# A two-layer preact conv kernel: two output channels per pointwise product, sums parted by rounding

## The chip, the cores and the metric

The kernel runs on one core of a Trainium2 chip. The metric is the device time of one execution in microseconds; before the change it is 2742.99 us, the median of three executions (2741.64 to 2746.07).

## What is computed

The input is 16 images of 512 channels and 64 x 64 pixels in float32. Layer 0: x is group-normalized, each pixel's vector is compared with 512 dictionary rows, and the row of the highest cosine replaces it where that cosine is over -0.25 (distance under 0.625); elsewhere the normalized vector stays. The result is added to x. Layer 1: a second group norm, then signs, a depthwise 3 x 3 convolution with sign weights, batch norm, signs, a pointwise 512 x 512 product with sign weights, batch norm, and again the addition to x.

```python
x = x + _L0_conv_ref(_gn(x), L0_conv_negative_dict)
# in it: sim = einsum('bchw,nc->bnhw', f_norm, d_norm); dist = (1 - sim) / 2
#        replace where min(dist) < 0.625 by negative_dict[argmin(dist)]
x = x + _L1_conv_ref(_gn(x), ...)
# in it: conv3x3_depthwise(sign(x), sign(w_dw)); batchnorm; conv1x1(sign(.), sign(w_pw)); batchnorm
```

## The kernel before

Channels lie on the partitions in four chunks (KC = 4), an image is eight blocks of 512 pixels (NB = 8), and a block is worked through in four steps (NT = 4), one for 128 pixels. Step s of image p does layer 0 of image p and, beside it, layer 1 of the image before; 17 x 32 steps in all, so the last 32 do layer 1 of the last image alone. Every engine has its own program written out in this order of steps, and semaphores tie them together. Tables by step (UNITS, PRODUCTS, BIASES, STATS) say which step does what.

Layer 0 of block g: ScalarE writes the normalized chunk g_ring (norm_chunk, L503), its half-precision part g_hi (high, L511) and the squares sq_ring (square, L516), one chunk a step and one block ahead. GpSimd writes the rest g_lo (low, L394), adds the squares (add_squares, L387) and issues four indirect gathers of the chosen rows (gather, L427). TensorE does 12 products a step into sim (L901 to L903), and once a block the norms (L887: ones times squares into four columns of misc), the mask kept spread over the partitions (L914), and once a step the transposes of the gathered rows into back (L925). VectorE finds the maximum (top, L716) and its place (where, L721), makes the choice in four small operations (choose, L729 to L735: q_min, taken, kept, row_at), merges (keep, L743) and adds to X (residual, L751). sq_ring and g_ring have two slots each, so ScalarE's square of a chunk waits for GpSimd's addition, and norm_chunk for GpSimd's g_lo.

Layer 1 goes by units: unit i is chunk i % 4 of rows u = i // 4 in both halves of the image, 16 a image, one every second step. Two pixels (upper and lower half of the image) share a depthwise product: ScalarE writes both sign maps (signs, L541), GpSimd packs them as upper x 128 + lower (pack, L417, with copies L413 and L416), TensorE sums nine taps into dwp (L945). Then VectorE parts them: round_lower (L758) and take_lower_off (L764), and ScalarE takes the signs (mids, L553). Of four units TensorE makes 8 pointwise outputs of four products each (pointwise, L957), and VectorE adds each to X (finish, L773). GpSimd adds the bias (L403). SP's queue stores and loads X and streams x_next for the next statistics (bn_stats, L648). neg_mean (L784) is the mean that the signs of an image need before its first unit.

```python
v.tensor_scalar(lower[:, i % 2], dwp[i % 2][:], ROUND, ROUND, ALU.add, ALU.subtract)
v.tensor_tensor(dwp[i % 2][:], dwp[i % 2][:], lower[:, i % 2], ALU.subtract)
```

These two lines are how VectorE parts a packed sum before the change: adding and taking off 1.5 x 2^23 rounds to a whole number.

## Time and profile before

| | |
|---|---|
| median of three executions | 2742.99 us |
| the profiled execution, its own time | 2744.24 us |
| its span | 2742.4 us |
| mean granted TensorE clock | 0.999 |
| busy: TensorE, VectorE, GpSimd, ScalarE | 2656.1, 2472.9, 2194.0, 2101.0 us |
| chain of waits by engine | PE 84%, DVE 6%, issue 3%, POOL 3%, DMA 2%, ACT 2% |

The chain of waits goes back from the last instruction and gives each piece of the span to the engine that ended it. PE is TensorE, PEld its weight loads, DVE VectorE, ACT ScalarE, POOL GpSimd. A matmul's duration holds its latency, so two that follow each other overlap, and what one costs is read from start to start. In a timeline "xN" merges N instructions of one kind, and the brackets give the idle time of the engine before the row and who ended it.

### The profile page before, as it was taken

The numbers are of one execution on the slowest core, as the hardware profiler recorded it, in microseconds if no ns is written. First come the engines' busy times: TensorE is split into PE (matmuls) and PEld (weight loads), VectorE is DVE, ScalarE is ACT, GpSimd is POOL, SyncE is SP. The second block draws the span as 40 slices with busy tenths as digits, with TensorE's granted clock in tenths as the row PEclk, the third lists the DMA queues.
The fourth block names the chain that finished last, engine by engine and source line by source line (L and its number), as shares of the span: only waits on it lengthen the run. The fifth ranks groups of instructions, "written<-read, shape, count | busy, mean of one in ns | idle before, by whom it ended". The sixth has DMA issues, their size and how long they took to land.

```text
span 2742.4 us, 45760 instructions
## 1 busy us (share of the span) xinstructions
PE 2656.1 (97%) x14192; PEld 1412.1 (51%) x14192; DVE 2472.9 (90%) x5575; ACT 2101.0 (77%) x3270; POOL 2194.0 (80%) x2189
## 2 busy tenths in 40 slices
PE   3989999999999999999999999999999999999989
PEld 1445555555555555555555555555555555555543
DVE  6998999899999999999989999999999989988877
ACT  5777787787878778787777778788787777878765
POOL 2878888788888888888888888887888888888865
PEclk9999999999999999999999999999999999999999
DMA  8344566556656555665665655665665665644334
GB/s 299 97 132 132 202 205 205 198 192 213 214 188 212 200 203 198 221 204 185 215 208 191 227 197 196 205 215 185 215 214 186 210 209 196 206 161 149 122 117 154
DMA packets 244676, 526.29 MB, mean 192 GB/s; under 512 B 22209, under 2 KB 22209, under 8 KB 244418
## 3 DMA queue, kind: packets, MB, share of 16 engines
q1 hardware_dynamic: 201792, 389.07, 39.8%
q0 software_dynamic: 40960, 134.25, 16.5%
q8 instruction: 116, 1.90, 0.3%
q14 instruction: 126, 1.03, 0.1%
q10 hardware_dynamic: 1682, 0.04, 0.0%
HBM read 389.06 MB, written 135.27 MB: 191 GB/s over the span
## 4 chain that ended last, share of the span: by engine, by line
PE 84%; DVE 6%; issue 3%; POOL 3%; DMA 2%; ACT 2%; SPq 0%; ACTq 0%; DVEq 0%; POOLq 0%
PE dwp L945 16%; PE pwp L957 15%; PE sim L901 14%; PE sim L903 14%; PE sim L902 14%; PE back L925 7%; PE misc L887 3%; DMA x_next<-in_x 2%; POOL rows L427 1%; DVE bn L648 1%; PE misc L914 1%; DVE X L773 1%; DVE X L751 1%; POOL g_lo L394 1%; DVE back L743 1%
## 5 line engine op out<-in xcount | busy, mean ns | idle before, releaser
L901 PE MATMUL sim<-dT_hi,g_hi 128*128 128x512 f16 x2048 | 776.1, 379 | 18.5 <-POOL g_lo L394 13.3
L903 PE MATMUL sim<-dT_hi,g_lo 128*128 128x512 f16 x2048 | 776.6, 379 | 0.0
L902 PE MATMUL sim<-dT_lo,g_hi 128*128 128x512 f16 x2048 | 776.5, 379 | 0.0
L516 ACT ACTIVATE sq_ring<-X,aff_q 128x512 f32<-128x512 f32 x512 | 411.9, 805 | 455.0 <-POOL sq_sum L387 455.0
L394 POOL TENSOR_TENSOR g_lo<-g_ring,g_hi 128x512 f16<-128x512 f32 x512 | 594.6, 1161 | 203.8 <-ACT g_hi L511 201.2
L427 POOL DMA_INDIRECT rows<-table,row_at x512 | 494.0, 965 | 254.3 <-DVE row_at L735 119.2
L945 PE MATMUL dwp<-plane,diag 128*128 128x512 bf16 x2304 | 547.3, 382 | 7.7 <-POOL plane L417 6.3
L716 DVE MAX8 tops<-sim 128x8 f32<-128x512 f32 x512 | 354.9, 693 | 149.4 <-PE sim L903 148.8
L957 PE MATMUL pwp<-mid,pw 128*128 128x512 fp8e4 x2048 | 483.8, 379 | 0.4 <-ACT mid L553 0.4
L503 ACT ACTIVATE g_ring<-X,aff_g 128x512 f32<-128x512 f32 x512 | 411.5, 804 | 79.0 <-POOL g_lo L394 77.3
L523 ACT ACTIVATE g_sel<-X,aff 128x512 f32<-128x512 f32 x512 | 411.1, 803 | 20.4 <-DVE back L743 20.0
L743 DVE COPY_PREDICATED back<-misc,g_sel 128x512 f32<-128x512 int32 x512 | 350.9, 685 | 15.7 <-PE back L925 7.0
L773 DVE SCALAR_TENSOR_TENSOR X<-pwp,bn_i,X 128x512 f32<-128x512 f32 x512 | 358.9, 739 | 6.5 <-PE pwp L957 4.2
L721 DVE FIND_INDEX8 top_at<-tops,sim 128x8 uint32<-128x512 f32 x512 | 353.3, 690 | 0.0
L945 PEld LDWEIGHTS dwp<-plane,diag 128*128 128x128 fp8e4 x2304 | 223.5, 97 | 234.8 <-POOL plane L417 7.8
L751 DVE SCALAR_TENSOR_TENSOR X<-back,X 128x512 f32<-128x512 f32 x512 | 343.8, 672 | 0.2
L901 PEld LDWEIGHTS sim<-dT_hi,g_hi 128*128 128x128 f16 x2048 | 213.1, 104 | 246.0 <-issue 21.6
L541 ACT ACTIVATE halves<-X,neg_mean 128x512 bf16<-128x512 f32 (+5 forms) x512 | 338.4, 709 | 0.0
L417 POOL TENSOR_TENSOR plane<-halves 128x512 bf16<-128x512 bf16 (+2 forms) x256 | 296.8, 1159 | 47.8 <-ACT halves L541 37.5
L648 DVE BATCH_NORM_STATS2 bn<-x_next 128x6 f32<-128x512 f32 x448 | 308.3, 688 | 23.8 <-DMA x_next<-in_x 23.2
L387 POOL TENSOR_TENSOR sq_sum<-sq_sum,sq_ring 128x512 f32<-128x512 f32 x256 | 325.4, 1271 | 1.1 <-ACT sq_ring L516 0.9
L903 PEld LDWEIGHTS sim<-dT_hi,g_lo 128*128 128x128 f16 x2048 | 200.0, 98 | 242.6 <-issue 1.0
(92 smaller groups left out, 3354.3 us busy)
## 6 DMA issues: line engine op xcount, KB each, us to landing
x_next<-in_x SPq DMA_DIRECT2D x448, 256.0 KB, 5.8
X<-in_x SPq DMA_DIRECT2D x96, 1024.0 KB, 6.8
out<-X SPq DMA_DIRECT2D x96, 1024.0 KB, 6.1
X<-in_x SPq DMA_DIRECT2D x64, 512.0 KB, 5.8
out<-X SPq DMA_DIRECT2D x64, 512.0 KB, 3.5
rows<-table,row_at POOLq DMA_INDIRECT x512, 5.6
rows<-in_L_conv_negative_dict SPq DMA_DIRECT2D x1, 1024.0 KB, 6.0
X<-in_L_conv_w_pw SPq DMA_DIRECT2D x1, 1024.0 KB, 8.9
```

The costliest lines, as they stand in the source:

```text
L394: pool.tensor_tensor(g_lo[:, g % 2, k], g_ring[:, k % 2], g_hi[:, g % 2, k], ALU.subtract).then_inc(lo_ok, 1)
L427: pool.indirect_dma_start(rows[:, g % 2, t, :], None, table[:, :], bass.IndirectOffsetOnAxis(row_at[:, g % 2, t:t + 1], 0)).then_inc(gathe ...
L503: a.activation(g_ring[:, k % 2], X[:, slot(g), k, px(b)], ACT.Identity, bias=aff_g[:, slot(g), 1, k:k + 1], scale=aff_g[:, slot(g), 0, k:k ...
L516: a.activation(sq_ring[:, k % 2], X[:, slot(g), k, block_px(g)], ACT.Square, bias=aff_q[:, slot(g), 1, k:k + 1], scale=aff_q[:, slot(g), 0 ...
L523: a.activation(g_sel[:, k % 2], X[:, slot(g), k, block_px(g)], ACT.Identity, bias=aff[:, slot(g), 1, k:k + 1], scale=aff[:, slot(g), 0, k: ...
L743: v.copy_predicated(back[:], misc[:].bitcast(I32), g_sel[:, k % 2]).then_inc(sel_ok, 1)
L773: v.scalar_tensor_tensor(xv, pwp[m % 2][:], bn_i[:, 1, n:n + 1], xv, ALU.mult, ALU.add).then_inc(out_ok, 1)
L901: t_.matmul(sim[t % 2][:], g_h, dT_hi[:, k], start=(k == 0), stop=False)
L902: t_.matmul(sim[t % 2][:], g_h, dT_lo[:, k], start=False, stop=False)
L903: last = t_.matmul(sim[t % 2][:], g_l, dT_hi[:, k], start=False, stop=(k == KC - 1))
L945: last = t_.matmul(dwp[i % 2][:], diag[:, k, tap], plane[:, k, dy:dy + ROWS, dx:dx + W], start=(tap == 0), stop=(tap == 8))
L957: last = t_.matmul(pwp[m % 2][:], pw[:, k, n * P:(n + 1) * P], mid[:, u % 2, k, m // KC], start=(k == 0), stop=(k == KC - 1))
```

## The change

- **Pointwise.** Weights of two output channel chunks go into one fp16 tensor, sign_a + sign_b / 1024, so a product of four matmuls gives both; there are 4 such pairs for four units in place of 8 outputs. VectorE rounds the sum to whole numbers into `whole` (split_pair); TensorE subtracts `whole` from the PSUM bank by a matmul with minus the identity (take_whole_off), and VectorE adds `whole` (add_first) and the rest (add_second) to X. The rounding point of a channel (round_at) is worked out at the start, since the parity of a sum decides how halves go.
- **Depthwise.** The lower sum is now written by ScalarE as fp8 in units of 2^-9, whose write rounds it (round_lower on ScalarE), and TensorE takes it off by a matmul (take_lower_off on TensorE).
- **Norms.** Four transposes of the summed squares into misc, and a sum along the free axis on VectorE (take_norm).
- **Choice.** Three operations in place of four; the zero row of the table moves to its end.
- Small tensors of the start now live in sq_sum; stores wait on two semaphores.

Not shown in the diff: renamed setup operands, the two constants minus16 and minus_units of GpSimd, the semaphores, and SP's waits.

```diff
+UNIT = 2.0 ** -9
 ROUND = 1.5 * 2 ** 23
+PACK = 1024.0
...
-        return STEPS * (q + 1) + 9 + 2 * KC * (u + 1) + m // 2 * 2
+        return STEPS * (q + 1) + 9 + 2 * KC * (u + 1) + 2 * m
     if q < NI - 1:
-        return STEPS * NI + 8 + m // 4
-    return STEPS * NI + 9 + KC * (u + 1) + m // 2
+        return STEPS * NI + 8 + m
+    return STEPS * NI + 9 + KC * (u + 1) + m
+
+
+def first_add_step(q, u, m):
+
+    step = product_step(q, u, m)
+    return step + (3 if step < STEPS * NI + 8 and m % 2 == 0 else 1)
...
+SPLITS = by_step((product_step(*pair) + 1, pair) for pair in PAIRS)
+FIRST_ADDS = by_step((first_add_step(*pair), pair) for pair in PAIRS)
+SECOND_ADDS = by_step((product_step(*pair) + 2, pair) for pair in PAIRS)
...
+        pw = sb("pw", [P, KC, 2, P], FP16)
...
-                pool.wait_ge(pick, 4 * g + 4)
+                pool.wait_ge(pick, 3 * g + 3)
...
+            def round_lower(q, i):
+
+                act.wait_ge(dw_ok, q * CS + i + 1)
+                a.activation(lower[:, i % 2], dwp[i % 2][:], ACT.Copy, scale=UNIT,
+                             saturate=False).then_inc(lower_ok, 1)
...
+                for q, i in UNITS.get(step - 1, []):
+                    round_lower(q, i)
...
+            v.tensor_scalar(bn_packed[:], bn_i[:, 1, :], PACK, None, ALU.mult)
+            v.scalar_tensor_tensor(pw[:].rearrange("p k j c -> p (k j) c"), sign_pairs[:, :, 1], 1.0 / PACK,
+                                   sign_pairs[:, :, 0], ALU.mult, ALU.add)
+            v.tensor_tensor(sign_products, sign_pairs[:, :, 1], sign_pairs[:, :, 0],
+                            ALU.mult).then_inc(overlap_in, 1)
+
+            def rounding_points():
+
+                dve.wait_ge(overlap_mm, 1)
+                then(v.tensor_scalar(overlap, pwp[0][:, 0:2], 0.5, None, ALU.mult))
+                then(v.tensor_scalar(nearest, overlap, ROUND, ROUND, ALU.add, ALU.subtract))
+                then(v.tensor_tensor(odd_half, overlap, nearest, ALU.subtract))
+                then(v.scalar_tensor_tensor(odd, odd_half, 4.0, odd_half, ALU.mult, ALU.mult))
+                v.tensor_scalar(round_at[:], odd, ROUND, None, ALU.add).then_inc(weights_ok, 1)
...
-                v.tensor_copy(n2[:, g % 2], misc[:, 0:NT]).then_inc(norm_used, 1)
+                v.reduce_sum(n2[:, g % 2], misc[:].rearrange("p (t c) -> p t c", t=NT), AX.X).then_inc(norm_used, 1)
...
-                dve.wait_ge(pick, 4 * g + 1)
-                v.scalar_tensor_tensor(taken[:], q_min[:], Q_FACTOR, n2[:, s], ALU.mult,
-                                       ALU.is_lt).then_inc(pick, 1)
-                dve.wait_ge(pick, 4 * g + 2)
-                v.tensor_scalar(kept[:, s], taken[:], -1.0, 1.0, ALU.mult, ALU.add).then_inc(pick, 1)
-                v.scalar_tensor_tensor(row_at[:, s], top_at[:, s, :, 0], 1.0, taken[:], ALU.add,
-                                       ALU.mult).then_inc(pick, 1)
+                dve.wait_ge(pick, 3 * g + 1)
+                v.scalar_tensor_tensor(kept[:, s], q_min[:], Q_FACTOR, n2[:, s], ALU.mult,
+                                       ALU.is_ge).then_inc(pick, 1)
+                dve.wait_ge(pick, 3 * g + 2)
+                v.scalar_tensor_tensor(row_at[:, s], kept[:, s], float(ND), top_at[:, s, :, 0], ALU.mult,
+                                       ALU.max).then_inc(pick, 1)
...
-            def round_lower(q, i):
-
-                dve.wait_ge(dw_ok, q * CS + i + 1)
-                at_least(dve, mid_ok, 2 * (q * CS + i - 1))
-                v.tensor_scalar(lower[:, i % 2], dwp[i % 2][:], ROUND, ROUND, ALU.add,
-                                ALU.subtract).then_inc(lower_ok, 1)
-
-            def take_lower_off(q, i):
-
-                dve.wait_ge(lower_ok, q * CS + i + 1)
-                v.tensor_tensor(dwp[i % 2][:], dwp[i % 2][:], lower[:, i % 2],
-                                ALU.subtract).then_inc(upper_ok, 1)
-
-            def finish(q, u, m):
-
-                n = m % KC
-                dve.wait_ge(pw_ok, 2 * CS * q + 2 * KC * u + m + 1)
-                dve.wait_ge(bias_ok, q * CS + KC * u + n + 1)
-                xv = X[:, q % 2, n, px(u + m // KC * NU)]
-                v.scalar_tensor_tensor(xv, pwp[m % 2][:], bn_i[:, 1, n:n + 1], xv, ALU.mult,
-                                       ALU.add).then_inc(out_ok, 1)
+            def split_pair(q, u, m):
+
+                n, j = q * CS + KC * u + m, m % 2
+                dve.wait_ge(pw_ok, n + 1)
+                at_least(dve, first_ok, n - 1)
+                at_least(dve, rest_ok, n - 1)
+                v.tensor_scalar(whole[:, j], pwp[j][:], round_at[:, j:j + 1], round_at[:, j:j + 1], ALU.add,
+                                ALU.subtract).then_inc(whole_ok, 1)
+
+            def add_first(q, u, m):
+
+                n, k = q * CS + KC * u + m, 2 * (m % 2)
+                dve.wait_ge(whole_ok, n + 1)
+                dve.wait_ge(bias_ok, q * CS + KC * u + k + 1)
+                xv = X[:, q % 2, k, px(u + m // 2 * NU)]
+                v.scalar_tensor_tensor(xv, whole[:, m % 2], bn_i[:, 1, k:k + 1], xv, ALU.mult,
+                                       ALU.add).then_inc(first_ok, 1)
+
+            def add_second(q, u, m):
+
+                n, k = q * CS + KC * u + m, 2 * (m % 2) + 1
+                dve.wait_ge(rest_ok, n + 1)
+                dve.wait_ge(bias_ok, q * CS + KC * u + k + 1)
+                xv = X[:, q % 2, k, px(u + m // 2 * NU)]
+                v.scalar_tensor_tensor(xv, pwp[m % 2][:], bn_packed[:, k:k + 1], xv, ALU.mult,
+                                       ALU.add).then_inc(second_ok, 1)
...
-                for q, i in UNITS.get(step - 1, []):
-                    round_lower(q, i)
-                for q, u, m in PRODUCTS.get(step - 1, []):
-                    finish(q, u, m)
-                for q, i in UNITS.get(step - 1, []):
-                    take_lower_off(q, i)
+                for q, u, m in SPLITS.get(step, []):
+                    split_pair(q, u, m)
+                for q, u, m in SECOND_ADDS.get(step, []):
+                    add_second(q, u, m)
...
                     keep(*returned(step))
                 if g < BLOCKS:
                     where(g, t)
+                for q, u, m in FIRST_ADDS.get(step, [])[:1]:
+                    add_first(q, u, m)
                 if returned(step):
                     residual(*returned(step))
+                for q, u, m in FIRST_ADDS.get(step, [])[1:]:
+                    add_first(q, u, m)
                 if after == 3:
...
-                    last = t_.matmul(misc[:, t:t + 1], sq_sum[:, g % 2, t * P:(t + 1) * P], ones[:],
-                                     start=True, stop=True)
+                    last = t_.transpose(misc[:, t * P:(t + 1) * P], sq_sum[:, g % 2, t * P:(t + 1) * P],
+                                        ident[:])
...
+                pe.wait_ge(lower_ok, q * CS + i + 1)
+                t_.matmul(dwp[i % 2][:], minus_units[:], lower[:, i % 2], start=False, stop=True,
+                          skip_group_check=True).then_inc(upper_ok, 1)
+
             def pointwise(q, u, m):
 
-                n = m % KC
+                n, j = q * CS + KC * u + m, m % 2
                 if m == 0:
                     pe.wait_ge(mid_ok, 2 * (q * CS + KC * (u + 1)))
-                pe.wait_ge(out_ok, 2 * CS * q + 2 * KC * u + m + 1)
+                at_least(pe, second_ok, n - 1)
                 for k in range(KC):
-                    last = t_.matmul(pwp[m % 2][:], pw[:, k, n * P:(n + 1) * P],
-                                     mid[:, u % 2, k, m // KC], start=(k == 0), stop=(k == KC - 1))
+                    last = t_.matmul(pwp[j][:], pw[:, k, j], mid[:, u % 2, k, m // 2], start=(k == 0),
+                                     stop=(k == KC - 1))
                 last.then_inc(pw_ok, 1)
 
+            def take_whole_off(q, u, m):
+                pe.wait_ge(whole_ok, q * CS + KC * u + m + 1)
+                t_.matmul(pwp[m % 2][:], minus16[:], whole[:, m % 2], start=False, stop=True,
+                          skip_group_check=True).then_inc(rest_ok, 1)
...
+                    take_lower_off(q, i)
+                for q, u, m in SPLITS.get(step, []):
+                    take_whole_off(q, u, m)
```

ScalarE, in a block with both layers, from the third step to the fourth. Before:

```order
L503 ACTIVATE g_ring<-X,aff_g 128x512
L553 ACTIVATE mid<-lower,bn_b,bn_i 128x512
L553 ACTIVATE mid<-dwp,bn_b,bn_upper 128x512
L523 ACTIVATE g_sel<-X,aff 128x512
L511 ACTIVATE g_hi<-g_ring 128x512
L516 ACTIVATE sq_ring<-X,aff_q 128x512
L541 ACTIVATE halves<-X,neg_mean 128x512 x2
L503 ACTIVATE g_ring<-X,aff_g 128x512
```

And now:

```order
L536 ACTIVATE g_ring<-X,aff_g 128x512
L592 ACTIVATE mid<-lower,bn_b,bn_lower 128x512
L592 ACTIVATE mid<-dwp,bn_b,bn_upper 128x512
L556 ACTIVATE g_sel<-X,aff 128x512
L544 ACTIVATE g_hi<-g_ring 128x512
L549 ACTIVATE sq_ring<-X,aff_q 128x512
L574 ACTIVATE halves<-X,neg_mean 128x512 x2
L584 ACTIVATE lower<-dwp 128x512
L536 ACTIVATE g_ring<-X,aff_g 128x512
```

The write of `lower` has come in between the sign maps (halves) and the next g_ring, in every odd step.

VectorE, the fourth step of a block and the beginning of the next. Before:

```order
L758 TENSOR_SCALAR lower<-dwp 128x512
L764 TENSOR_TENSOR dwp<-dwp,lower 128x512
L711 COPY n<-misc 128x4
L716 MAX tops<-sim 128x8
L743 COPY_PREDICATED back<-misc,g_sel 128x512
L721 MAX_INDEX top_at<-tops,sim 128x8
L751 SCALAR_TENSOR_TENSOR X,x_sums<-back,X 128x512
L729 SCALAR_TENSOR_TENSOR q_min<-tops 128x4
L731 SCALAR_TENSOR_TENSOR taken<-q_min,n 128x4
L734 TENSOR_SCALAR kept<-taken 128x4
L735 SCALAR_TENSOR_TENSOR row_at<-top_at,taken 128x4
L648 BN_STATS bn<-x_next 128x6
```

And now, from the choice of such a step through the first step of the next block:

```order
L784 SCALAR_TENSOR_TENSOR q_min<-tops 128x4
L786 SCALAR_TENSOR_TENSOR kept<-q_min,n 128x4
L789 SCALAR_TENSOR_TENSOR row_at<-kept,top_at 128x4
L703 BN_STATS bn<-x_next 128x6
L814 TENSOR_SCALAR whole<-pwp,round_at 128x512
L771 MAX tops<-sim 128x8
L797 COPY_PREDICATED back<-misc,g_sel 128x512
L776 MAX_INDEX top_at<-tops,sim 128x8
L823 SCALAR_TENSOR_TENSOR X<-whole,bn_i,X 128x512
L805 SCALAR_TENSOR_TENSOR X,x_sums<-back,X 128x512
L823 SCALAR_TENSOR_TENSOR X<-whole,bn_i,X 128x512
L703 BN_STATS bn<-x_next 128x6
```

Both additions that read `whole` stand in the first step of a block, on either side of the residual; the parting of the depthwise sum is gone from this queue.

## Rows read from the trace of the kernel before

**Rows 1.** Busy time by engine, 200 to 2500 us; columns in the first line.

```profile
core 0: us, PE busy (x) PEld busy (x) DVE busy (x) ACT busy (x) POOL busy (x), PEclk, DMA share, GB/s
200.00:2500.00 2300.00, 2285.74 (x12277) 1222.67 (x12276) 2116.27 (x4800) 1806.07 (x2799) 1902.10 (x1891) 1.00 0.59 199
```

**Rows 2.** Timeline of GpSimd, 1401 to 1423 us: start, us, engine, line, [idle before].

```profile
1401.08 1.02 POOL L427 DMA_INDIRECT rows<-table,row_at  x1 [1.60 <-DVE row_at L735]
...
1408.47 1.26 POOL L387 TENSOR_TENSOR sq_sum<-sq_sum,sq_ring 128x512 f32<-128x512 f32 x1
...
1414.02 1.16 POOL L394 TENSOR_TENSOR g_lo<-g_ring,g_hi 128x512 f16<-128x512 f32 x1 [0.73 <-ACT g_hi L511]
...
1417.88 1.16 POOL L394 TENSOR_TENSOR g_lo<-g_ring,g_hi 128x512 f16<-128x512 f32 x1 [0.37 <-ACT g_hi L511]
...
1419.36 1.16 POOL L417 TENSOR_TENSOR plane<-halves 128x512 bf16<-128x512 bf16 x1
```

**Rows 3.** Timeline of ScalarE, 1409 to 1418.5 us.

```profile
1409.76 0.81 ACT L516 ACTIVATE sq_ring<-X,aff_q 128x512 f32<-128x512 f32 x1 [4.40 <-POOL sq_sum L387]
...
1411.89 0.76 ACT L553 ACTIVATE mid<-dwp,bn_b,bn_upper 128x512 fp8e4<-128x512 f32 x1
...
1413.26 0.62 ACT L511 ACTIVATE g_hi<-g_ring 128x512 f16<-128x512 f32 x1
1413.78 0.80 ACT L516 ACTIVATE sq_ring<-X,aff_q 128x512 f32<-128x512 f32 x1
...
1417.12 0.61 ACT L511 ACTIVATE g_hi<-g_ring 128x512 f16<-128x512 f32 x1
```

**Rows 4.** Groups of instructions, shapes apart: count, busy us, mean ns, idle before.

```profile
L394 POOL TENSOR_TENSOR g_lo<-g_ring,g_hi 128x512 f16<-128x512 f32 x512 | 594.6, 1161 | 203.8 <-ACT g_hi L511 201.2
...
L427 POOL DMA_INDIRECT rows<-table,row_at x512 | 494.0, 965 | 254.3 <-DVE row_at L735 119.2 <-issue 105.8 <-ACT g_hi L511 28.6
...
L764 DVE TENSOR_TENSOR dwp<-dwp,lower 128x512 f32<-128x512 f32 x256 | 178.9, 699 | 8.4
L758 DVE TENSOR_SCALAR lower<-dwp 128x512 bf16<-128x512 f32 x256 | 172.6, 674 | 20.0 <-PE dwp L945 19.9
...
L486 ACT ACTIVATE dT_hi<-sim 128x512 f16<-128x512 f32 x4 | 2.4, 597 | 6.9 <-PE sim L864 6.9
```

**Rows 5.** Timeline of TensorE, 1401.5 to 1409 us, then 1415 to 1416.5.

```profile
1401.80 0.60 PE L925 MATMUL back<-ident,rows 128*128 128x128 f32 x4
1402.24 2.13 PE L945 MATMUL dwp<-plane,diag 128*128 128x512 bf16 x9
1404.20 0.38 PE L901 MATMUL sim<-dT_hi,g_hi 128*128 128x512 f16 x1
...
1407.23 1.89 PE L957 MATMUL pwp<-mid,pw 128*128 128x512 fp8e4 x8
1408.96 0.38 PE L901 MATMUL sim<-dT_hi,g_hi 128*128 128x512 f16 x1
...
1415.38 0.95 PE L887 MATMUL misc<-ones,sq_sum 128*128 128x1 f32 x8
...
1416.19 0.38 PE L901 MATMUL sim<-dT_hi,g_hi 128*128 128x512 f16 x1
```

**Rows 6.** Waits: engine, what waits, for whom, us in total, times, longest.

```profile
ACT plane L537 <- DVE neg_mean L784: 22.3, 15, 4.8
```

**Rows 7.** Timeline of GpSimd and VectorE, 1068.9 to 1071.2 us.

```profile
1069.23 1.16 POOL L417 TENSOR_TENSOR plane<-halves 128x512 bf16<-128x512 bf16 x1
...
1069.78 0.63 DVE L729 SCALAR_TENSOR_TENSOR q_min<-tops 128x4 f32<-128x4 f32 x1
...
1071.14 1.02 POOL L427 DMA_INDIRECT rows<-table,row_at  x1 [0.75 <-DVE row_at L735]
```

**Rows 8.** Timeline of VectorE at the start, of TensorE at the end.

```profile
28.65 14.33 DVE L648 BATCH_NORM_STATS2 bn<-X 128x6 f32<-128x512 f32 x24
...
2668.61 2.14 PE L945 MATMUL dwp<-plane,diag 128*128 128x512 bf16 x9 [2.57 <-POOL plane L417]
...
2724.36 2.13 PE L945 MATMUL dwp<-plane,diag 128*128 128x512 bf16 x9
```

122 lines of the change are left out of this document (75 added, 47 removed).

## The prediction

> **What bounds the kernel now.** I read four views in this order: the busy time of the long even stretch, the costs by line, then one block of four steps on TensorE, GpSimd and ScalarE side by side. The stretch from 200 to 2500 us shows TensorE busy for 2285.7 of 2300 us at full granted clock, VectorE for 2116, GpSimd for 1902 and ScalarE for 1806 [rows 1]. So TensorE is the bound, with under 1% of slack, and the first question is what it would need after the change. The second is which engine stops the block next, because TensorE is not far ahead of a loop that the busy shares hide.
>
> That loop is GpSimd with ScalarE. In the block that begins at 1401 GpSimd starts to issue four gathers, then works on to the end of its last pack at 1420.52 [rows 2]: 19.4 us. In it two idle gaps, 0.73 and 0.37 us, stand in front of g_lo and both wait for ScalarE's g_hi. ScalarE in turn stood still until GpSimd's third addition of squares had ended (4.40 us in front of 1409.76) and then ran without a gap up to the g_hi of the fourth chunk at 1417.12 [rows 3]. So from the first gather to the last pack there is no slack at all: 8.7 us of GpSimd, then 8.1 us of ScalarE (1409.76 to 1417.88, with GpSimd's other work beside it), then 2.6 us of GpSimd. Only the gap between the last pack and the next gather is slack. In front of the 512 gather issues GpSimd idles for 254.3 us [rows 4]; 384 of these gaps are the 0.30 us between the issues of one block, 115 us, which leaves 139 us in front of 128 first issues. About 8 of it lies in the last block, so it is 131 / 127 = 1.03 us for each block. 120 of the 128 blocks, 15 images, carry both layers.
>
> **The change, part by part.**
>
> *TensorE.* A 512-column product costs 0.216 us from start to start (the eight pointwise ones: 1408.96 - 1407.23 = 1.73) [rows 5]. 1024 of the 2048 pointwise products go; 256 subtractions of the lower sum and 256 of the whole part come in, each one product of 512 columns. Net -512 x 0.216 = -110.6 us. The norms of a block take 0.81 us now (1415.38 to 1416.19); as four transposes they should cost what the four transposes of back cost, 1402.24 - 1401.80 = 0.44 [rows 5]: -0.35 x 128 = -45 us. TensorE alone could be 155 us shorter. By the block: 48 products of sim 10.4 us, four returns of back 1.8, two depthwise sums 3.9, the pointwise products 3.5, norms 0.8 and the mask 0.2 are 20.5 us now, and 19.3 then.
>
> *VectorE.* It loses round_lower (172.6 us) and take_lower_off (178.9 us) [rows 4], and gets 256 roundings of the packed product. Those read 512 elements of PSUM as round_lower does, so 0.674 us each, 173 us. The additions to X stay 512. take_norm now sums 512 PSUM elements in place of copying 4: between nothing and 0.674 us x 128 more; I take the upper end, +66 us after the 0.16 us copy is taken off. One choice operation of some 0.2 us goes, -26. Net about -140 us of 2473. Per block VectorE then needs 17.8 us and is not the bound. The addition of the first channel reads both its tensors from SBUF; no large instruction of the trace does. Its cost is bounded by 0.67 us (as one with PSUM) and by twice that. Even twice, 2 x 0.67 more in a block leaves VectorE at 19.1 us, under the 20 us of the loop below.
>
> *ScalarE.* It gets 256 Copy operations from PSUM to fp8. dT_hi, a Copy of the same size from PSUM, takes 0.597 us [rows 4]; back to back the next starts 0.52 us after a g_hi (1413.26, 1413.78) [rows 3]. I take 0.52; the other end is 0.76, the mid that writes fp8 with a bias [rows 3]. The Copy stands right behind signs of an odd step. In the second step of a block that place is covered: ScalarE has 4.40 us to wait there anyway. In the fourth it lies between sq_ring (1413.78) and g_hi (1417.12), on the path without a gap. So the last g_lo, the last pack and the next gather move by 0.52 us in seven of eight blocks. In the block in which the sign maps of a new image begin, ScalarE waits for neg_mean instead: 22.3 us in 15 waits, 4.8 of them in the last image, so 1.25 each [rows 6]. It takes the 0.52 and, with TensorE and VectorE ahead, the rest of the wait can go too. Sum: +0.52 x 7 x 15 = +55 us, and -0.6 x 14 or so = -9 us.
>
> *The gap before the gather.* TensorE now has time in hand, so row_at comes earlier. Counting from the last g_lo of a block, TensorE needs 15.6 us to the end of that block's products (its 19.3 us, less the nine products that don't need this g_lo, 1.94, and less what stands behind the products in the fourth step, 1.75), VectorE some 3.3 us more to row_at (four operations of 512 elements at some 0.65 us, 0.6 for the choice), together 18.9 us. GpSimd is ready for the gather 20 + 1.45 us after that same g_lo. So the wait for row_at should shrink from 1.03 us to what the issue itself needs. There is a floor, and it has a second part: at 1069.78 q_min, four elements a partition with both inputs in SBUF, took 0.63 us and ended when GpSimd's pack did (1069.23 + 1.16 = 1070.39), as an operation of four elements does not need that long; two more operations and row_at follow, and the gather came 0.75 us after the pack [rows 7]. The floor is thus 0.15 us if the three operations fall into GpSimd's idle time, 0.6 if they are caught by the pack; I take 0.3, nearer to the first, since by the count above they fall 2.5 us before the pack's end. 119 blocks x -0.73 = -87 us; with the two ends -105 and -51.
>
> *The large additions against GpSimd.* The same trace row says that a VectorE operation with two SBUF inputs and a GpSimd operation exclude each other. The change has 256 such operations of 512 elements. In all images but the last they stand in the first step of a block, behind FIND_INDEX8 and behind the residual, that is some 2.7 and 4.1 us after the last g_lo. GpSimd's four gather issues, 4 x 0.965 + 3 x 0.30 = 4.8 us [rows 4], then run from about 1.7 to 6.5 us after it. So they meet the issues and no operation of GpSimd on tensors, and cost it nothing as long as an issue does not need what the addition holds. The trace has no two-input operation during an issue. The bounds: nothing, or a full 0.7 us for each of two additions a block. I take nothing. The Trainium skill (SBUF — State Buffer, section Who interferes with whom) says that a VectorE instruction with two SBUF inputs contends with a GpSimd instruction that reads SBUF; for the first half of that, q_min agrees. It says of descriptor generation that such an instruction seems not to stop it (inferred there). By the first rule taken strictly the sum would be that of the fourth case below; by the second it stays.
>
> *Start and end.* Two 1024-element operations and three small ones are put in front of VectorE's statistics of the first image, which run without a gap (24 in 14.33 us, 0.60 each) [rows 8]: 4 x 0.60 + 0.2 = +2.6 us. At the end, the depthwise sums of the last image start at 2668.61 and the sixteenth at 2724.36, 3.7 us apart on average [rows 8]. TensorE now waits in each for ScalarE's sign of the upper sum, which waits for TensorE's own subtraction: 1.96 depthwise + 0.87 + 0.22 + 0.2 of handing over + 0.76 + 0.1 = 4.1 us, 15 times, +6 us; the last products and additions +1, the steps before it -1. Sum of both: +9 us.
>
> **The sum.** 2744.2 (the profiled execution) - 87 - 9 + 55 + 9 = 2712 us; the median of the runs shown is 1.2 us lower, so 2711 us. TensorE goes from 99% to about 96% busy. Its own 155 us are lost almost whole, for they uncover the loop of GpSimd and ScalarE, and the change lengthens that loop.
>
> **The rivals.** *Second case, no gain.* row_at keeps being caught by GpSimd's pack, and some blocks keep a wait of another kind: the floor is 0.75 us as in [rows 7], so -0.28 x 119 = -33 in place of -87, and without the 9 of neg_mean: 2744 - 33 + 55 + 9 = 2775 at worst; with half of it caught 2749. For it: the 0.75 us stand in many blocks now. Against it: there TensorE sets the time, so row_at is late. *Third case, the loop gives way.* If the copy finds room and the gaps shrink further, TensorE's floor decides: 2744 - 155 + 9 = 2598 us, and blocks of 19.3 us. Against it: the 19.4 us without slack of [rows 2] are already more than 19.3. *Fourth case, slower.* The large additions hold up the gather issues, or slide behind them to the g_lo that follows: from the point at which one of two a block costs GpSimd 0.7 us, that is 0.7 x 120 = +84 us and 2795; with both, 2880 us. For it: q_min shows the exclusion. Against it: the place of the additions.
>
> **How the numbers follow.** First case 0.56, its own range 2690 to 2746 (floor of the gap, 0.52 or 0.76 us for the copy in part). Second 0.18, third 0.12, fourth 0.14. Leaving out the fourth and most of the third gives 2655 to 2768, where the lower end allows for a copy that is partly hidden. 0.2% is 5.5 us, which is about what a measurement can tell here: below 2737.5 lie 0.53 of the first case and the third, 0.65; within it 0.12; above 0.23.
>
> **What would show it.** Right: gather to last pack grows from 19.4 to about 19.9 us, the idle time in front of g_lo from 204 to some 260 us, that in front of the gathers falls under 180; TensorE shows waits for g_lo in most blocks; q_min mostly under 0.2 us. Wrong: blocks under 19.6 us; additions of the first channel of over 1.3 us, or gather issues of over 1.0 us (the fourth case); TensorE waiting for lower or whole rather than g_lo, which would be a chain that I count as having 1 us or more in hand.

## The result: slower, by x_next behind SyncE's stores

The changed kernel takes 2803.5 us, the median of its runs (2799.3 to 2806.7), beside 2743.9 for the kernel before on the same chip: a ratio of 1.022 (95% interval 1.020 to 1.023), so it is slower, and by some 2%. The prediction was 2711, in a range of 2655 to 2768. The profiled execution has a span of 2797.6 us, 55.2 above the one before (2742.4).

Where these 55.2 us lie can be read from GpSimd's gathers alone. The first one comes 1.1 us later (69.9 for 68.8). From there to the first gather of the last block it is 2614.3 us in place of 2573.1, +41.2. After it come 113.4 us in place of 100.6, +12.8 (rounded, +55.1).

The busy times of the same stretch as in [rows 1] moved as predicted: TensorE 2163 of 2300 us for 2286, that is 94%, with VectorE at 2045, ScalarE at 1880 and GpSimd at 1893.

```profile
200.00:2500.00 2300.00, 2163.00 (x11203) 1105.28 (x11201) 2045.24 (x4394) 1879.83 (x2967) 1893.43 (x1853) 0.99 0.61 196
```

So TensorE got its time free, and the kernel is slower all the same. The groups of instructions, in the columns of [rows 4], show what the added operations cost, and where engines now stand idle:

```profile
L425 POOL TENSOR_TENSOR g_lo<-g_ring,g_hi 128x512 f16<-128x512 f32 x512 | 594.8, 1162 | 256.3 <-ACT g_hi L544 253.8
L458 POOL DMA_INDIRECT rows<-table,row_at x512 | 508.3, 993 | 228.0 <-issue 112.3 <-DVE row_at L789 100.4 <-PE dwp L1007 5.2
L703 DVE BATCH_NORM_STATS2 bn<-x_next 128x6 f32<-128x512 f32 x448 | 307.6, 687 | 89.5 <-DMA x_next<-in_x 89.5
L823 DVE SCALAR_TENSOR_TENSOR X<-whole,bn_i,X 128x512 f32<-128x512 f16 x256 | 237.6, 929 | 0.0
L814 DVE TENSOR_SCALAR whole<-pwp,round_at 128x512 f16<-128x512 f32 x256 | 204.0, 797 | 40.5 <-PE pwp L1024 40.5
L584 ACT ACTIVATE lower<-dwp 128x512 fp8e4<-128x512 f32 x256 | 149.0, 582 | 50.0 <-PE dwp L1007 49.9
```

The idle time in front of g_lo is 256 us, as forecast (204 to some 260). That in front of the gathers is 228 and not under 180. And a wait stands there that the prediction never names: VectorE's group statistics (bn) wait 89.5 us for x_next, the next image's pixels that SyncE streams in; before it was 23.2. The chain that ended last, in order of time (start, length, what), has x_next's transfers among its longest pieces, once or twice in each image from 2 to 14, and in eight of these also one of VectorE's first additions:

```profile
392.31 9.00 DMA x_next<-in_x
415.94 7.65 DMA x_next<-in_x
437.81 2.25 DVE X L823
```

The first of these, on SyncE's queue (SPq; out<-X is a store, X<-in_x a load) and on VectorE:

```profile
391.34 0.40 SPq L357 DMA_DIRECT2D out<-X  x1
391.78 0.48 SPq L341 DMA_DIRECT2D X<-in_x  x1
392.31 1.91 SPq L347 DMA_DIRECT2D x_next<-in_x  x2
```

```profile
390.58 0.73 DVE L823 SCALAR_TENSOR_TENSOR X<-whole,bn_i,X 128x512 f32<-128x512 f16 x1
...
401.33 0.69 DVE L703 BATCH_NORM_STATS2 bn<-x_next 128x6 f32<-128x512 f32 x1 [4.78 <-DMA x_next<-in_x]
...
410.96 0.17 DVE L789 SCALAR_TENSOR_TENSOR row_at<-kept,top_at 128x4 uint32<-128x4 bf16 x1
```

SyncE's store at 391.34 goes out when the addition of 390.58 has ended (391.31). A load of X follows, and behind both come two x_next transfers; the first lands 9 us after its issue. VectorE stands idle for 4.78 us, row_at is late, and GpSimd's next gather comes at 411.92 after 3.16 us of idle time. The queue's own waits (engine, who waits, for whom, total, times, longest) name the order: in total 578 us of waiting for the two additions (L832 the second, L823 the first) stand in front of stores, and x_next is queued behind. Such waits do harm only where x_next is due; the kernel before has more of them, 1262 us.

```profile
SPq L347 <- DVE bn L703: 1791.7, 417, 72.5
SPq L356 <- DVE X L832: 317.1, 147, 21.3
SPq L357 <- DVE X L823: 261.0, 28, 10.6
```

From the gathers' starts and the ends of the last packs, for the eight blocks of an image (means over images 2 to 14, us), with two of the experiments beside:

```
block            0     1     2     3     4     5     6     7    sum
gather to pack
 before        20.81 19.54 19.18 19.44 19.54 19.45 19.42 19.45 156.8
 changed       19.90 20.39 19.91 20.28 20.39 20.32 20.17 20.06 161.4
 stream_first  19.83 20.39 19.65 19.91 20.46 20.31 20.06 19.97 160.6
idle from the pack to the next gather
 before         0.73  0.71  0.98  1.76  2.41  0.48  0.92  0.75   8.7
 changed        0.15  0.15  3.39  1.38  1.52  0.22  0.15  0.15   7.1
 stream_first   0.15  0.15  0.17  0.50  1.45  0.20  0.15  0.15   2.9
```

In five blocks the idle time fell to 0.15 or 0.22 us, the floor that the prediction had bounded with 0.15 to 0.6. Blocks 2, 3 and 4 spoil it, block 2 most; the gap of block 4 stays at 1.45 us in stream_first, where x_next is no longer late, so that one is not x_next's.

A second thing stands in block 2. When VectorE is late, TensorE runs out of work, and its granted clock, 1.00 in nearly all the rest, falls to 0.50. In the block above TensorE was idle for 2.34 us up to 402.79, and from 403.0 to 406.4 the clock was at half: two products that follow each other started 0.43 us apart in place of 0.22. There are nine such stretches of 3.4 or 6.8 us in the changed kernel between 200 and 2500 us, 41 us in all, each in a block 2; stream_first has none there and the kernel before one, of 3.4 us. So part of what x_next costs may come by way of the clock; no run tells how much.

So the first question for the runs was what makes x_next late.

### The profile page after: what moved, and what is told of

Same layout as the page of the kernel before. It is cut to its first block, busy times and chain, and to the rows that moved or that the text cites. A ratio compares the mean times of both kernels' runs of the same rounds, so it can differ in the third digit from the quotient of the medians.

```text
span 2797.6 us, 43771 instructions
## 1 busy us (share of the span) xinstructions
PE 2554.5 (91%) x13176; PEld 1298.4 (46%) x13176; DVE 2424.1 (87%) x5199; ACT 2224.9 (80%) x3526; POOL 2224.6 (80%) x2191
## 3 DMA queue, kind: packets, MB, share of 16 engines
q14 instruction: 126, 1.03, 0.1%
## 4 chain that ended last, share of the span: by engine, by line
DVE 20%; POOL 19%; issue 19%; ACT 18%; PE 16%; DMA 7%; ACTq 0%; SPq 0%; DVEq 0%; POOLq 0%
DMA x_next<-in_x 7%; POOL rows L458 6%; POOL g_lo L425 6%; PE dwp L1007 5%; ACT g_ring L536 4%; POOL sq_sum L418 4%; DVE X L805 3%; ACT mid L592 3%; ACT halves L574 3%; ACT g_hi L544 3%; DVE X L823 3%; DVE bn L703 3%; DVE back L797 2%; PE sim L963 2%; DVE tops L771 2%
## 5 line engine op out<-in xcount | busy, mean ns | idle before, releaser
L458 POOL DMA_INDIRECT rows<-table,row_at x512 | 508.3, 993 | 228.0 <-issue 112.3
L771 DVE MAX8 tops<-sim 128x8 f32<-128x512 f32 x512 | 355.2, 694 | 140.9 <-PE sim L965 137.1
L556 ACT ACTIVATE g_sel<-X,aff 128x512 f32<-128x512 f32 x512 | 411.7, 804 | 2.4 <-DVE back L797 2.2
L703 DVE BATCH_NORM_STATS2 bn<-x_next 128x6 f32<-128x512 f32 x448 | 307.6, 687 | 89.5 <-DMA x_next<-in_x 89.5
L797 DVE COPY_PREDICATED back<-misc,g_sel 128x512 f32<-128x512 int32 x512 | 350.8, 685 | 20.0 <-PE back L987 10.8
L987 PE MATMUL back<-ident,rows 128*128 128x128 f32 x2048 | 311.5, 275 | 39.1 <-DVE X L805 36.9
L1007 PEld LDWEIGHTS dwp<-plane,diag 128*128 128x128 fp8e4 x2304 | 217.1, 97 | 274.7 <-POOL plane L448 34.4
L963 PEld LDWEIGHTS sim<-dT_hi,g_hi 128*128 128x128 f16 x2048 | 203.6, 99 | 285.3 <-issue 75.6
L544 ACT ACTIVATE g_hi<-g_ring 128x512 f16<-128x512 f32 x512 | 316.7, 619 | 0.4
```

What stands on the lines that cost most here:

```text
L458: pool.indirect_dma_start(rows[:, g % 2, t, :], None, table[:, :], bass.IndirectOffsetOnAxis(row_at[:, g % 2, t:t + 1], 0)).then_inc(gathe ...
L556: a.activation(g_sel[:, k % 2], X[:, slot(g), k, block_px(g)], ACT.Identity, bias=aff[:, slot(g), 1, k:k + 1], scale=aff[:, slot(g), 0, k: ...
L963: t_.matmul(sim[t % 2][:], g_h, dT_hi[:, k], start=(k == 0), stop=False)
L1007: last = t_.matmul(dwp[i % 2][:], diag[:, k, tap], plane[:, k, dy:dy + ROWS, dx:dx + W], start=(tap == 0), stop=(tap == 8))
```

## Experiments: x_next and the order of transfers

**no_stream** leaves out all but the first two x_next transfers.

```diff
-                if p > 2 or n > 1:
-                    sp.wait_ge(stat_bn, p * NB * KC + n - 1)
+                if p > 2 or n > 1:
+                    return
```

> The changed kernel with only the first two of the 448 transfers of x_next; the statistics of images 2 to 15 are taken of what lies there, so the norms of these images are not the reference's. Neither wait nor traffic of x_next is left. Theory A: all of the loss in these blocks goes: eight blocks take the loop of GpSimd and ScalarE, 161.4 us, and 0.15 us in front of each gather, 162.6 us, so 2710 to 2725 us. Rival B: at least half of the 5.9 us of an image stays: 2755 to 2800 us.

Measured 2739.4 us, ratio 0.9985 (0.9975 to 0.9995), between the two ranges. Block 2 takes 19.8 us from gather to gather, for 23.3. So x_next, its wait and its traffic together, cost the changed kernel 64 us.

**stores_early** puts stores and loads one step earlier (`+ 3` to `+ 2` in the table of `ready`).

> The changed kernel with its stores, and so the loads behind them, one step earlier in SP's order (ready at the product's step + 2 in place of + 3), so that a load no longer starts in the first step of a block, where the four gathers run. Theory A (transfers): the two blocks in eight that lose time do so because VectorE's statistics wait for x_next, which stands behind a store and a load of 1 MB and beside the gathers. It expects the waits for x_next to fall from 89 us to under 30, the period of eight blocks from 168.5 to 163 to 165 us and the time to 2720 to 2760 us. Rival B (VectorE's own order): row_at is late in these blocks because of VectorE's work (statistics, the rounding, the first addition), and the waits for x_next only fill time that is lost anyway: 2790 to 2810 us.

Measured 2948.4 us, 1.075 (1.073 to 1.078); both numbers missed. VectorE's waits for x_next grew to 197.9 us, and SyncE waited 1074.7 us for the second addition in place of 317.1. A store issued before its additions are done blocks the queue for what stands behind it: the 28 x_next transfers for which VectorE waited were issued 10.8 us on average after their half of the buffer was free. TensorE's clock was at half for 219 us of this run, so here too part of the loss may come by way of the clock.

**stream_first** swaps the order inside a step.

```diff
 for step in range(TOTAL):
+    for p, n in STATS.get(step + 1, []):
+        if p > 1:
+            stream(p, n)
     for q, b, i in stores.get(step, []):
...
-    for p, n in STATS.get(step + 1, []):
-        if p > 1:
-            stream(p, n)
```

> The changed kernel, with one thing moved: in each step SyncE issues the step's x_next transfers before the step's store and load of X instead of behind them. Theory A1 (x_next is late because SyncE stands in front of it, waiting for VectorE's second addition): the VectorE waits for x_next fall from 89 us to under 30, blocks 2 to 4 of an image lose 1.5 to 3 us each, total 2755 to 2775. Theory A2 (x_next is late because the 1 MB load of X and the store fill the DMA engines at the same time, in whatever order they are issued): most x_next transfers are still caught by the load issued a step before them; waits over 60 us, total 2790 to 2805.

Measured 2738.3 us, 0.998 (0.997 to 0.999): more than A1 promised, and as fast as with no x_next at all.

What the swap does can be read from the 22 transfers of x_next for which VectorE waits over 0.3 us in the changed kernel, followed through four runs (means in us; the half of the buffer is free when the statistics that read it last have ended):

```
                      free to issue   issue to landing   VectorE's wait
changed                    4.8              8.8               4.1
stream_first               0.03             2.7               0
before                     2.3              6.7               0.6
before_stores_later        0.03             3.1               0
```

The transfer is issued 4.8 us sooner and, ahead of the store and the load in place of behind them, lands 6.1 us faster. In stream_first there are 9.3 us from the free buffer to the use. Either part alone (4.8 + 2.7, or 8.8) would by these means have fitted into them, so theory A2 is wrong in that the order is not indifferent, but the time beside the 1 MB load has its share in the lateness.

VectorE waits 10.2 us for x_next in all; row_at is on time, and the idle time in front of the gathers is 176.4 us, under the 180 of the prediction.

**before_stores_later** and **before_later_stream_first** are the kernel before, with the changed kernel's places for stores and loads (`+ 1` to `+ 3`), and then with the swap as well.

> The kernel before, with its stores and loads of X two steps later, in the very steps in which the changed kernel has them (stores in the third step of a block, 1 MB loads in the first, with the four gathers); nothing else. Theory A (the new place of these transfers is by itself what makes x_next late): VectorE waits for x_next over 50 us where the kernel before has nearly none, 2775 to 2800. Rival B (the place is harmless; only the longer chain of the changed kernel, whose second addition ends late, makes SyncE wait): 2740 to 2755, x_next waits under 20 us.

> The kernel before with its stores and loads two steps later (before_stores_later, 2731.5) and with the x_next transfers of a step issued ahead of its store and load, as stream_first has them. Theory (x_next is not late in the kernel before, so its order gains nothing there, and the change by itself costs some 7 us in this order of transfers): 2727 to 2736. Rival (the order of issue helps whatever kernel it is in): 2700 to 2720, and the change would cost 20 to 40 us by itself.

Measured 2731.5 (0.995, 0.993 to 0.997) and 2732.0 (0.997, 0.995 to 0.998). The first is under both of its ranges, the second in that of its theory. Theory A of the first fell: the new place of the transfers is harmless there; it takes away even the 23.2 us that VectorE waited for x_next. The kernel before adds to X once, directly behind its product, so its stores find their additions done and SyncE stands in front of nothing: 302 us of waiting for them, in 31 waits, where the kernel before has 1262 in 160. Nothing is left for the swap to gain. With both kernels in the better order of transfers, the change costs 2738.3 - 2732.0 = 6 us (4 us by the two ratios, whose intervals overlap: 0.9981 and 0.9967). So of its 60 us, some 54 are the queue's.

## Experiments: the loop, and what VectorE's first addition does in it

**dw_on_dve** gives the parting of the depthwise sums back to VectorE, as in the two lines of the kernel before.

> The changed kernel with the parting of the depthwise sums back on VectorE (rounding and subtraction, lower as fp8 whole numbers); the pairs of output channels, the transposed norms and the shorter choice stay. Theory of the loop: ScalarE's write of lower costs 0.52 us in the fourth step of seven blocks of eight; without it gather to last pack is 19.5 us again. VectorE has 2 x 1.37 us more a block. If the loop were all, 2799 - 55 - 8 (the end of the program) = 2736 us. If VectorE is loaded too high by this (19.2 us a block and waits for x_next on top), the late row_at eats it: 2780 to 2830 us.

Measured 3096.1 us, 1.127 (1.124 to 1.130), far above both numbers. Gather to pack took 19.8 us in blocks 3 to 7, for 20.2 on average in the changed kernel and 19.5 before, so about half of the lengthening went with the write of lower. But VectorE is then busy for 2202 of the 2300 us from 200 to 2500, and GpSimd's waits for row_at are 315 us. Two more things stand in this trace, and the run doesn't part them from the load: 22 of VectorE's first additions take over 2.5 us, up to 8.41 (more on these below), and TensorE's clock is at half for 377 us. That VectorE has too much to do is thus not shown to be the whole cause of the 293 us over the changed kernel.

**act_order** moves ScalarE's write of lower and the sign maps (together `unit_work`) in the fourth step (`late`) behind g_hi, in this order; the gathered row g_sel stood ahead of g_hi already; **order_stream_first** adds the swap, **order_no_stream** leaves x_next out.

```diff
-                for q, i in UNITS.get(step + 1, []):
-                    if i:
-                        signs(q, i)
-                for q, i in UNITS.get(step - 1, []):
-                    round_lower(q, i)
+                late = t == NT - 1 and g + 1 < BLOCKS
+                if not late:
+                    unit_work(step)
...
                     high(g + 1, t)
+                    if late:
+                        unit_work(step)
                     square(g + 1, t)
```

> The changed kernel, where ScalarE in the fourth step of a block does g_ring, g_sel and g_hi first, then the write of lower, then the sign maps. Theory of the loop: GpSimd's second wait for g_hi (0.84 us a block) goes, gather to last pack falls from 20.2 to about 19.4 us in most blocks, so -0.8 x 100 = -80 us, less where TensorE then waits 1 us for lower: 2730 to 2760 us. Rival: other waits (x_next, row_at) hold the blocks, and less than 20 us come: 2780 to 2800 us.

> The changed kernel with ScalarE's order in the fourth step of a block changed (gathered row, sign maps and the write of lower behind g_hi, as in act_order) and with only the first two x_next transfers, so that the statistics of images 2 to 15 are taken from what lies in that buffer. Theory A (with x_next out of the way the loop of GpSimd and ScalarE is the bound, and the write of lower stands in it): against no_stream (2739) each of eight blocks loses 0.5 to 0.9 us, 2650 to 2680. Rival B (VectorE or the sign maps are at their limit too, so the time only moves from the loop to other waits): within 15 us of 2739.

> Both edits, ScalarE's new order of act_order and SyncE's new order of stream_first. Theory A1 (x_next stands behind SyncE's wait for the second addition; that is why act_order grew block 2 to 27.8 us): block 2 falls under 23 us and with the shorter loop the total is 2710 to 2740, under both kernels. Theory A2 (DMA bandwidth, order of issue indifferent): block 2 stays over 26 us, total 2805 to 2825.

Measured 2821.5 (1.028, 1.026 to 1.030), 2807.0 (1.022, 1.021 to 1.024) and 2806.5 (1.022, 1.021 to 1.024). In all three, blocks 5 to 7 lost 0.7 to 0.9 us from gather to pack, as the loop theory says. But block 2 took 27.6 to 27.8 us from gather to gather, x_next or not, so the first two missed both of their numbers. The third fell into its rival's (2805 to 2825), but not for the rival's reason: without x_next's traffic the time is the same. I took the sign maps for the cause, which now stood behind ScalarE's wait for TensorE, and tried **lower_last**: stream_first, with the write of lower alone behind g_hi.

> stream_first (2738), with ScalarE's write of lower in the fourth step of a block put behind g_hi, and nothing else: unlike in act_order the sign maps stay where they were, so that GpSimd's plane doesn't wait behind ScalarE's wait for TensorE's depthwise sum. Loop theory (that write is 0.5 us in the loop of GpSimd and ScalarE in seven of eight blocks): the stretch from gather to last pack shrinks by 0.5 us and GpSimd's own waits by as much, 7 x 0.5 x 15 = 52 us at most, 30 at least as row_at then becomes late in some blocks: 2685 to 2710, block 2 stays under 20.5 us. Rival (act_order's loss in block 2 came from the late lower itself, not from the sign maps behind it): block 2 over 24 us, total 2780 to 2810.

Measured 2872.6 us, 1.048 (1.045 to 1.050). Theory and rival both missed: the sign maps were not it. Its timelines of GpSimd and of VectorE in block 2 of an image show what was:

```profile
401.82 0.95 POOL L458 DMA_INDIRECT rows<-table,row_at  x1 [0.30 <-issue]
402.79 1.17 POOL L425 TENSOR_TENSOR g_lo<-g_ring,g_hi 128x512 f16<-128x512 f32 x1
403.91 1.28 POOL L448 TENSOR_TENSOR plane<-halves 128x576 bf16<-128x576 bf16 x1
405.14 1.26 POOL L418 TENSOR_TENSOR sq_sum<-sq_sum,sq_ring 128x512 f32<-128x512 f32 x1
406.37 1.15 POOL L425 TENSOR_TENSOR g_lo<-g_ring,g_hi 128x512 f16<-128x512 f32 x1
407.50 1.22 POOL L434 TENSOR_SCALAR X<-X,bn_b 128x1152 f32<-128x1152 f32 x1
408.70 1.25 POOL L418 TENSOR_TENSOR sq_sum<-sq_ring 128x512 f32<-128x512 f32 x1
```

```profile
400.85 0.73 DVE L828 SCALAR_TENSOR_TENSOR X<-whole,bn_i,X 128x512 f32<-128x512 f16 x1
...
402.11 8.40 DVE L828 SCALAR_TENSOR_TENSOR X<-whole,bn_i,X 128x512 f32<-128x512 f16 x1
```

The same addition, both operands in SBUF, takes 0.73 us and then 8.40. The second began under the fourth gather's issue, and ended 0.56 us after the last of six GpSimd instructions that followed each other without a gap (409.95). Additions of over 2.5 us number 13 in act_order and 13 in order_no_stream, all of them in block 2, and 16 in lower_last, in blocks 1 and 2 (and 22 in dw_on_dve, in the same blocks).

In the changed kernel and stream_first there are none. In their blocks 1 and 2 the addition begins over a microsecond before the fourth issue does. In the later blocks of the changed kernel it often begins about 0.26 us after it, and 29 of the 256 take 1.62 to 2.44 us (an expectation below counts 30 of 255), one of them in the chain above (437.81). The border is sharp: of the additions that begin under a fourth issue, those from 0.26 us after its start on are held and those up to 0.25 us are not, in the changed kernel, stream_first, act_order and lower_last alike. With their 0.73 us the latter are done at about the time at which g_lo starts, 0.97 us after the issue did.

The held additions of the changed kernel stay short of 8.40 us by what follows g_lo: in 28 of the 29 GpSimd goes on from g_lo, without a gap, to a small COPY of plane. The addition gets its turn ahead of it and the COPY takes 0.77 us for its usual 0.29. In the 8.40 us case the pack (a TENSOR_TENSOR) follows g_lo directly. That rule isn't strict: in four cases of lower_last an addition that began under the pack got in ahead of a TENSOR_TENSOR.

While VectorE is held, TensorE runs out of work, and then its clock falls. In the same block of lower_last it was idle for 6.12 us up to 414.28, and from 411.7 on the clock was at half:

```profile
414.28 1.12 PE L992 MATMUL back<-ident,rows 128*128 128x128 f32 x4 [6.12 <-DVE X L810]
415.19 3.77 PE L1012 MATMUL dwp<-plane,diag 128*128 128x512 bf16 x9
```

The nine depthwise products take 3.77 us for 2.13 at full clock [rows 5]. It is at half for 147 us of lower_last.

**lower_last_adds_early** and **first_adds_early** move the two first additions of a step ahead on VectorE, right behind top (L771), where the first gather issues run; the one has lower_last's other edits, the other is the changed kernel with nothing else.

```diff
                     top(g, t)
+                for q, u, m in FIRST_ADDS.get(step, []):
+                    add_first(q, u, m)
...
-                for q, u, m in FIRST_ADDS.get(step, [])[:1]:
-                    add_first(q, u, m)
...
-                for q, u, m in FIRST_ADDS.get(step, [])[1:]:
-                    add_first(q, u, m)
```

> lower_last (2872.6), with the two first additions moved as in first_adds_early. Theory (what spoiled lower_last is VectorE's first addition, held up for up to 8.4 us by GpSimd's instructions behind the gathers): no addition over 2.5 us, blocks 1 and 2 back to 20 to 20.5 us, loop shorter by 0.5 us than in stream_first, total 2690 to 2715. Rival (the late write of lower itself starves TensorE and VectorE, and the long addition is only where it shows): blocks 1 and 2 over 23 us, 2820 or more.

> The changed kernel (SyncE's order as there), with both first additions of a step placed on VectorE right behind the search for the eight highest, in place of one ahead of and one behind the residual; so they begin under the first gather issues and not under the fourth. Theory (GpSimd holds such an addition up when it begins under the last issue, in 30 of 255 cases, 49 us in all, and SyncE's store waits for that addition with x_next behind it): the additions over 1.15 us fall from 30 to under 10, the waits for x_next fall by a half or more since the store is ready 1.5 us sooner, 2750 to 2785. Rival (the long additions cost nothing on the path, and SyncE's wait for the second addition is what counts): 2790 to 2810.

Measured 2713.3 (0.990, 0.989 to 0.992) and 2785.8 (1.017, 1.015 to 1.018). The move alone takes 159 us off lower_last, no addition takes over 1.16 us any more, the clock is at half for 14 us in place of 147, and its blocks take 19.9 to 21.2 us. That settles the cause: the held additions, with the idle time and the low clock that follow them. The changed kernel alone gains 18 us by it, with the waits for x_next at 84.9 us (I had expected half): a store that is ready a little sooner is still ahead of x_next, which for the 22 transfers above is issued 3.7 us after the buffer is free, for 4.8. Now the additions run under the issues, and these get longer:

```profile
L458 POOL DMA_INDIRECT rows<-table,row_at x512 | 524.7, 1025 | 191.2 <-issue 104.7 <-DVE row_at L794 66.0 <-PE dwp L1010 12.5
```

1025 ns of one in lower_last_adds_early, 978 in stream_first, 965 before [rows 4]. The four issues of a block with their gaps take 5.05 us on average, for 4.84 in stream_first.

**first_adds_apart** (stream_first, both at one step behind their product, so that one falls in the third step), **last_on_dve** (stream_first, the last image's depthwise sums parted by VectorE), **all_three** (these two with lower_last) and **adds_early_last_on_dve**:

```diff
-    return step + (3 if step < STEPS * NI + 8 and m % 2 == 0 else 1)
+    return step + 1
```

> stream_first (2738), with each pair's first addition one step behind its product, so one in the third step and one in the first step of a block in place of two in the first, in which the four gathers are issued. Port theory (prediction's fourth case: a VectorE addition with both operands in SBUF holds up a gather's issue; in stream_first 21 issues of 512 take over 1.1 us, where the kernel before has 1): under 8 such issues, 4 to 10 us less, 2728 to 2735. Rival (the issues are long for another reason, or the third step has no room for the addition and row_at or back is late): 2738 to 2760 with the long issues still there or with VectorE waits grown by as much.

> stream_first (2738), with the parting of the depthwise sums of the last image alone (after the last gather) back on VectorE, as in the kernel before. Theory (ScalarE's write of lower and TensorE's subtraction stand in the chain of the last image, 4.27 us a step against 3.7 before): steps fall to 3.7 to 3.8, 6 to 9 us less, 2729 to 2733. Rival (the step is long because VectorE's split and TensorE's subtraction of the pairs take their turn, so VectorE has no room): steps of 4.3 us or more, 2738 to 2750.

> The three edits of lower_last, first_adds_apart and last_on_dve together, over stream_first. If each is right by its theory the gains add up, but for what row_at's floor takes: 2670 to 2695, under both kernels by over 2%. If the rivals hold, it is no faster than the best of the three.

> lower_last_adds_early, with the parting of the last image's depthwise sums on VectorE (as in last_on_dve, which was 7.5 us under stream_first). If the terms add up: 7 us under lower_last_adds_early, 2683 to 2708, and at or under all_three (2703). Rival (the first additions' new place makes row_at late in most blocks): over 2715.

Measured 2724.3 (0.994, 0.992 to 0.996), 2730.8 (0.996, 0.995 to 0.998), 2703.0 (0.986, 0.984 to 0.988) and 2704.6 (0.986, 0.985 to 0.988). The first gained more and the third less than expected. In first_adds_apart 14 issues still take over 1.1 us (I had said under 8), and 113 additions are held up by some 0.9 us each, 106 of them by GpSimd's addition of squares in the third step. The gain of 14 us is more than the shorter issues explain (0.3 us an image), and I can't name all of it. last_on_dve brings the last image's depthwise steps from 4.3 to 3.5 us. The last two are 1.4% under the kernel before, and 1.0% under before_stores_later (2731.5), the kernel before with the better place for its stores. In all_three, where no addition takes over 2.5 us, the write of lower behind g_hi is worth 14 us, if the other two edits add up (2724.3 less the 7.5 of last_on_dve is 2716.8, against 2703.0), where in lower_last it cost 134; what differs for it is the place of VectorE's first additions.

## Why the prediction was wrong

Point by point, against its own steps. Where x_next distorts the changed kernel, stream_first is the cleaner measure.

- **TensorE is freed, and the loop of GpSimd and ScalarE sets the block: right.** The write of lower took 582 ns of one, 0.5 us back to back. Gather to pack grew in blocks 1 to 7 by 0.5 to 0.9 us, 4.7 an image in stream_first, for 7 x 0.52 = 3.6 predicted.
- **neg_mean: right.** Block 0 went from 20.81 to 19.83 us where 0.6 less was forecast.
- **"So the wait for row_at should shrink from 1.03 us to what the issue itself needs": the step that failed.** It counts TensorE's and VectorE's work to row_at and no transfer. In stream_first the idle time fell by 5.8 us in images 2 to 14, and by 80 us over images 1 to 15, close to the 87 of the prediction. In the changed kernel it fell by 1.6 an image and 27 us in all, since block 2 above all waits for x_next. The diff showed it: a store had to wait for two additions (first_ok and second_ok), the second two steps behind its product and the first of every other pair three, where one addition a step behind it had done before. I costed SyncE's queue at nothing and didn't name what stands behind its waits. That is the 64 us of no_stream, and the whole of the miss in sign: without them the kernel is level with the one before (2739.4 or 2738.3).
- **"So they meet the issues and no operation of GpSimd on tensors, and cost it nothing": wrong in part.** They met the issues, and the issues got longer (993 ns for 965, 14 us in sum). Of the additions 28 also ran on behind g_lo. In stream_first the issues take 7 us more in sum than before, and first_adds_apart gained 14 us by moving half of the additions, so the price there is small and not nothing. The fourth case's 84 us did not come; in lower_last such a loss came, and larger.
- **VectorE's parts.** The rounding of the packed product takes 797 ns and not 674, the first addition 929 on average with 0.73 as its plain length, which lies within the bounds given.
- **The end: mis-sized.** I took +6.4 us; it was +12.8. The depthwise steps of the last image went to 4.27 us, for 4.1 predicted (+8.7 in place of +6). The stretch from the last block's gather to the first of them got 1 us shorter, as forecast. What is left, 5 us, is the last pairs: TensorE waits for VectorE's second addition and VectorE for TensorE's subtraction in turn, 2.6 us for each pair, where I had put +1.

```profile
2779.03 1.04 PE L1024 MATMUL pwp<-mid,pw 128*128 128x512 fp8e4 x4 [1.13 <-DVE X L832]
...
2781.72 1.02 PE L1024 MATMUL pwp<-mid,pw 128*128 128x512 fp8e4 x4 [1.22 <-DVE X L832]
```

The sum with these sizes, against the profiled span: first gather +1.4, first gather to last block -24.0, after it +15.3, that is -7.3, which is stream_first's span of 2735.1. So even without x_next's delay the gain would have been 7 of the 32 us predicted. Of the 17 us by which the middle fell short of the predicted -41, gather to pack takes 8 (54 us more over images 1 to 15, for 55 - 9 = 46 predicted), the gaps 7 (80 less for 87) and image 0, which has no layer 1 beside it, 2. The end is 9 us over its term. So even without x_next, and with the mechanism right, the gain was over-stated more than four times, by terms that each missed by 7 to 9 us. Of the rivals none named a transfer: the fourth case, slower, had 2795 us, near the measured 2803.5, but by held-up gathers, and that nearness is luck.

## What to carry to other kernels

Where a change moves a store or gives it one more thing to wait for, list what stands behind it on the same queue and when that is needed; late additions here held up a transfer that had nothing to do with them, and swapping two loops was worth 65 us. A small move of one instruction can only be judged with its neighbours: the same edit of ScalarE gave +134 us and, by a sum of two other edits, -14 us. And when a change is compared, give the old kernel the same luck: its own stores two steps later were worth 13 us (2731.5, beside 2744.4 on the same chip).

## What the runs showed of the hardware

A VectorE instruction with both operands in SBUF, begun under a gather's issue, was held through up to six GpSimd instructions on tensors in a row, 8.40 us for 0.73, and every addition of over 1.15 us ended 0.54 to 0.56 us after one of them (in the changed kernel 28 of 29 after g_lo). The Trainium skill (SBUF — State Buffer, section Who interferes with whom) says that such an instruction contends with a GpSimd instruction that reads SBUF, since the two share a pair of ports that is locked by one at a time. The traces agree, and show besides that the wait can run on from one GpSimd instruction to the next, and that it ended early where a small COPY came next: the addition got in, and the COPY took 0.77 us for 0.29. The same section infers that the generation of a gather's descriptors isn't stopped by it. The runs differ: 35 of 512 issues took over 1.1 us in the changed kernel, up to 1.48, where the kernel before has one, and they fell together with first additions in 34 cases. Most issues with an addition beside them are not longer, though: their median is 0.95 us with and without.

TensorE's granted clock fell from 1.00 to 0.50, that is from 2.4 to 1.2 GHz, after TensorE had been idle for 2.34 us (changed kernel, up to 402.79) and within an idle time of 6.12 us (lower_last, up to 414.28), and stayed there for 3.4 and 6.8 us. TensorE's products took up to twice as long in these stretches, so a wait of VectorE cost TensorE more than its own length.
